# Halving the first weight piece, moving three down products to other banks, and reordering every engine's calls in a cross-attention and FP4 feed-forward kernel

## What was changed

Five things change. The first gate-and-up piece (4 chunks) becomes two pieces of 2 chunks, so gate and up have four pieces and the products themselves keep three banks (`BANKS`). DVE scales the first of these (`w_over_scale(0)`), POOL the others. The low halves of the second chunk group, which POOL made, are all made by DVE. The down products of tiles 5, 6 and 7 go to the three banks of gate and up, and wait for `gate_times_up(7)` in place of the `add_down` before. And the calls of all engines, the loads among them, stand in new orders; with them `h_over_scale(1)` goes from DVE to POOL and the number of `fill_idle` matmuls from 47 to 60. Three sets (`GATED_ON_POOL` and its like) are empty and do nothing.

```diff
-    GU = [(0, 4), (4, 8), (8, CH)]
+    GU = [(0, 2), (2, 4), (4, 8), (8, CH)]
+    BANKS = [(0, 4), (4, 8), (8, CH)]
-    FIRST_CHUNKS = GU[0][1] // 2
+    mag_at = [BANK] + [0] * (GU_PIECES - 1)
-        w_mag = [gu_ps[:, 0:blocks_of[k] * BLOCK] if k < GU_PIECES else ...
+        w_mag = [gu_ps[:, mag_at[k]:mag_at[k] + blocks_of[k] * BLOCK] if k < GU_PIECES else ...
         def down_view(n):
+            if n in DOWN_BANKS:
+                return gu_ps[:, DOWN_BANKS[n] * BANK:DOWN_BANKS[n] * BANK + D]
             return down_ps[:, 0:D]
+        DOWN_BANKS = {5: 0, 6: 1, 7: 2}
-        WLO_ON_POOL = (1,)
+        WLO_ON_POOL = ()
...
+            load_w(1)
             load_w(0)
-            load_rest_of_w()
-            load_ctxT()
-            load_x(0)
-            load_w(1)
-            load_xT(0)
             load_w(2)
             load_w(3)
+            load_ctxT()
+            load_xT(0)
+            load_x(0)
             load_x(1)
-            load_ctx()
+            load_w(4)
+            load_w(5)
             load_x(2)
             load_xT(1)
+            load_ctx()
...
+            def w_over_scale(k):
+                c, _ = chunks_of[k]
+                dve.wait_ge(w_inverted, k + 1)
+                v = rows_of_pairs(w_v[k][:], c)
+                dve.tensor_tensor(v, v, over_pairs(w_inv[:, own(k)], c), ALU.mult).then_inc(w_v_ready[k], 1)
...
             w_block_max(0)
-            w_block_max_of_rest()
+            w_block_max(1)
             w_block_scale(0)
+            w_block_scale(1)
             w_reciprocal(0)
+            w_reciprocal(1)
             w_inverse(0)
-            w_block_max(1)
-            w_block_scale(1)
-            w_reciprocal(1)
+            w_block_max(2)
+            w_inverse(1)
+            w_over_scale(0)
+            w_block_scale(2)
+            w_block_max(3)
+            w_round_up(0)
...
+            def last_tile_read():
+                pe.wait_ge(h_ready[TILES - 1], 1)
             def down(n):
                 if n == 0:
                     pe.wait_ge(zT_saved, PAIRS)
+                elif n in DOWN_BANKS:
+                    last_tile_read()
                 else:
                     pe.wait_ge(rows_ready[n - 1], 1)
...
-            fill_idle(10)
+            fill_idle(20)
             center_ctx()
-            fill_idle(8)
+            fill_idle(3)
             score(0)
-            fill_idle(7)
+            fill_idle(4)
             transpose_tops(0)
+            fill_idle(9)
+            spread_exponents(0)
             transpose_probs(0)
-            spread_exponents(0)
+            fill_idle(3)
             score(1)
...
```

More of the change, by code:

```diff
@@ L98, in xattn_fp4_ffn_kernel @@
         w_v = [sb(f"w_v{k}", [P, blocks_of[k] * BLOCK]) for k in range(PIECES)]
-        w_mag = [gu_ps[:, 0:blocks_of[k] * BLOCK] if k < GU_PIECES else sb(f"w_mag{k}", [P, blocks_of[k] * BLOCK]) for k in range(PIECES)]
+        w_mag = [gu_ps[:, mag_at[k]:mag_at[k] + blocks_of[k] * BLOCK] if k < GU_PIECES else sb(f"w_mag{k}", [P, blocks_of[k] * BLOCK]) for k in range(PIECES)]
         w_grid = [sb(f"w_grid{k}", [P, blocks_of[k] * BLOCK], F16) for k in range(PIECES)]
@@ L175, in xattn_fp4_ffn_kernel @@
         w_maxed, w_scaled, w_reciped = sem("w_maxed"), sem("w_scaled"), sem("w_reciped")
-        w_inverted, w_v_ready, w_mag_ready = sem("w_inverted"), sem("w_v_ready"), sem("w_mag_ready")
+        w_inverted, w_mag_ready = sem("w_inverted"), sem("w_mag_ready")
+        w_v_ready = [sem(f"w_v_ready{k}") for k in range(PIECES)]
         w_sum_ready, w_grid_ready = sem("w_sum_ready"), sem("w_grid_ready")
@@ L197, in xattn_fp4_ffn_kernel @@
         zT_ready, zT_saved = sem("zT_ready"), sem("zT_saved")
-        gu_ready, silu_ready = sem("gu_ready"), sem("silu_ready")
+        gu_ready, silu_ready = sem("gu_ready"), [sem(f"silu_ready{part}") for part in range(2)]
         h_ready = [sem(f"h_ready{n}") for n in range(TILES)]
@@ L394, in w_over_scale @@
                 v = rows_of_pairs(w_v[k][:], c)
-                pool.tensor_tensor(v, v, over_pairs(w_inv[:, own(k)], c), ALU.mult).then_inc(w_v_ready, 1)
+                pool.tensor_tensor(v, v, over_pairs(w_inv[:, own(k)], c), ALU.mult).then_inc(w_v_ready[k], 1)
             def z_over_scale(q):
@@ L479, in _ @@
             z_scale_low(1)
-            z_scale_high(2)
             z_over_scale(1)
-            z_over_scale(2)
+            rstd(1, 2)
             h_over_scale(0)
             rstd(1, 3)
-            scale_times_exponent(0)
-            half_of_down_exponent()
-            scale_times_exponent(1)
-            z_scale_low(2)
-            h_scale_high(0)
-            z_scale_high(3)
+            z_over_scale(2)
+            z_scale_high(2)
+            h_over_scale(1)
+            z_scale_low(2)
+            half_of_down_exponent()
+            h_scale_high(0)
+            h_over_scale(2)
+            scale_times_exponent(0)
+            h_scale_low(0)
+            z_scale_high(3)
+            z_over_scale(3)
+            z_scale_low(3)
+            h_over_scale(3)
+            scale_times_exponent(1)
+            h_scale_high(1)
+            h_scale_low(1)
+            h_scale_high(2)
+            h_over_scale(4)
+            scale_times_exponent(2)
+            scale_times_exponent(4)
+            h_scale_low(2)
+            h_scale_high(4)
             out_factor(0)
+            h_over_scale(5)
+            h_scale_low(4)
             out_factor(1)
[L493 to L507, removed]
+            out_factor(2)
+            h_over_scale(6)
             h_scale_high(5)
-            out_factor(2)
-            out_factor(3)
             scale_times_exponent(5)
             h_scale_low(5)
-            h_over_scale(6)
+            out_factor(3)
             h_over_scale(7)
@@ L621, in _ @@
             squares(0, 0, 1)
+            sum_x(1, 0)
+            sum_x(1, 1)
+            squares(0, 1, 0)
+            exps(0, 1)
             exps(0, 0)
-            exps(0, 1)
-            sum_x(1, 0)
-            squares(0, 1, 0)
+            squares(0, 1, 1)
+            sum_x(2, 0)
             save_probsT(0)
-            sum_x(1, 1)
-            sum_x(2, 0)
             sum_x(2, 1)
-            squares(0, 1, 1)
             squares(0, 2, 0)
             squares(0, 2, 1)
-            w_magnitude(1)
@@ L634, in _ @@
-            sum_x(3, 0)
-            sum_x(3, 1)
+            w_magnitude(2)
+            exps(1, 1)
+            exps(1, 0)
             squares(1, 0, 0)
             squares(1, 0, 1)
-            exps(1, 0)
-            exps(1, 1)
             save_probsT(1)
+            sum_x(3, 0)
             normalise(0, 0)
             normalise(0, 1)
-            save_gu(0)
+            exps(2, 0)
+            w_magnitude(3)
+            exps(2, 1)
+            squares(1, 1, 0)
+            squares(1, 1, 1)
@@ L644, in _ @@
+            save_probsT(2)
+            sum_x(3, 1)
+            z_magnitude(0)
             squares(0, 3, 0)
             squares(0, 3, 1)
[L646 to L650, removed]
+            save_gu(0)
             save_gu(1)
-            save_probsT(2)
-            w_magnitude(3)
             w_magnitude(4)
-            z_magnitude(0)
+            w_magnitude(5)
+            save_zT(0)
             save_gu(2)
+            save_gu(3)
@@ L657, in _ @@
             normalise(1, 0)
+            normalise(1, 1)
+            save_gu(4)
+            save_gu(5)
+            exps(3, 1)
+            exps(3, 0)
             squares(1, 2, 0)
+            silu_of_gate(0, 0)
+            silu_of_gate(0, 1)
+            save_probsT(3)
             squares(1, 2, 1)
[L660 to L664, removed]
+            z_magnitude(1)
+            squares(1, 3, 0)
             normalise(2, 0)
@@ L666, in _ @@
             normalise(2, 1)
[L667 to L675, removed]
+            silu_of_gate(1, 0)
             silu_of_gate(1, 1)
-            silu_of_gate(1, 0)
             save_zT(1)
             h_magnitude(0)
+            squares(1, 3, 1)
             silu_of_gate(2, 0)
+            z_magnitude(2)
@@ L681, in _ @@
+            silu_of_gate(2, 1)
             save_dn(0)
             save_dn(1)
-            silu_of_gate(2, 1)
+            h_magnitude(1)
             normalise(3, 0)
+            normalise(3, 1)
+            silu_of_gate(3, 0)
             save_dn(2)
-            normalise(3, 1)
-            h_magnitude(1)
-            silu_of_gate(3, 0)
             silu_of_gate(3, 1)
@@ L691, in _ @@
             h_magnitude(2)
-            save_dn(3)
-            save_dn(4)
             z_magnitude(3)
             silu_of_gate(4, 0)
+            save_dn(3)
             silu_of_gate(4, 1)
+            save_dn(4)
             save_hT(0, 0)
+            h_magnitude(3)
+            silu_of_gate(5, 0)
             save_hT(0, 1)
-            h_magnitude(3)
+            save_zT(3)
+            silu_of_gate(5, 1)
+            h_magnitude(4)
+            silu_of_gate(6, 0)
             save_hT(1, 0)
             save_hT(1, 1)
```

(263 more changed lines are left out.)

161 lines of the change are left out of this document (45 added, 116 removed).

## What the kernel has to compute

```python
def fp4_quant_dequant(x):                       # along the last dim, BLOCK = 16
    xb = x.reshape(shape[:-1] + (shape[-1] // BLOCK, BLOCK))
    scale = jnp.maximum(jnp.max(jnp.abs(xb), axis=-1, keepdims=True) / 6.0, 1e-12)
    idx = jnp.searchsorted(_MID, jnp.abs(xb / scale))
    return (_GRID[idx] * jnp.sign(xb) * scale).reshape(shape)

def fp4_linear(x, w):                           # x @ w.T, both quantised
    return jnp.einsum('bsk,nk->bsn', fp4_quant_dequant(x), fp4_quant_dequant(w))

# x (16, 512, 256), ctx (16, 64, 256), w_gate and w_up (704, 256), w_down (256, 704), all float32
x = x + softmax(layernorm(x) @ ctx^T) @ ctx
z = layernorm(x)
x = x + fp4_linear(silu(fp4_linear(z, w_gate)) * fp4_linear(z, w_up), w_down)
```

## Baseline

| what | value |
|---|---|
| median of 3 runs | 109.67 us (108.58 to 110.11) |
| the profiled execution | 109.0 us |
| its span, slowest core (all cores) | 106.9 us (105.1 to 106.9) |
| PE matmul busy | 89.1 us, 83% |
| DVE busy | 90.7 us, 85% |
| ACT busy | 67.1 us, 63% |
| POOL busy | 42.7 us, 40% |

### One profiled run, no edit

How to read it: one execution, slowest core, us unless ns; L and a number is a source line. 1 busy time by engine, 2 the same in 40 slices (tenths; PEclk the granted TensorE clock), 3 DMA queues, 4 the chain that set the end, 5 groups by cost and what they waited for, 6 DMA issues and landing times.

```text
span 106.9 us, 1904 instructions; the slowest of 8 cores (105.1 to 106.9 us)
## 1 busy us (share of the span) xinstructions
PE 89.1 (83%) x599; PEld 54.1 (51%) x599; DVE 90.7 (85%) x230; ACT 67.1 (63%) x143; POOL 42.7 (40%) x69
## 2 busy tenths in 40 slices
PE   5983999449999948869796959799999997799980
PEld 2251546125676833524644434448556476576650
DVE  1534899999669999999999999999999999798901
ACT  4016499679749999926799558958176173754230
POOL 6053249647753060090540592920264705710000
PEclk9999769965559999999999999999999999999999
DMA  3999995000000000000000000000000200020211
GB/s 72 228 272 291 280 336 212 0 0 9 3 0 0 0 0 0 0 0 6 0 0 0 0 3 3 0 0 6 0 0 0 104 0 0 0 98 0 101 52 49
DMA packets 2969, 5.69 MB, mean 53 GB/s; under 512 B 336, under 2 KB 720, under 8 KB 2960
## 3 DMA queue, kind: packets, MB, share of 16 engines
q1 hardware_dynamic: 2960, 5.57, 16.9%
HBM read 4.52 MB, written 1.05 MB: 52 GB/s over the span
## 4 chain that ended last, share of the span: by engine, by line
PE 50%; DVE 28%; issue 8%; ACT 6%; DMA 3%; POOL 2%; SPq 0%; DVEq 0%; POOLq 0%
PE gu_ps L1351 17%; PE down_ps L1374 10%; PE down_ps L1377 6%; PE down_ps L1230 4%; PE hT_ps L1362 3%; DMA w_v<-w_gu_dram 3%; DVE h L921 3%; PE mag_ps L1268 3%; PE mag_ps L1249 2%; DVE w_grid L821 2%; POOL w_v L395 2%; ACT hT L599 2%; DVE z_grid L906 2%; DVE z L901 2%; PE hT_ps L1303 2%
## 5 line engine op out<-in xcount | busy, mean ns | idle before, releaser
L1351 PE MATMUL gu_ps<-wgu,zT 128*128 128x512 f16 (+1 forms) x144 | 30.1, 361 | 4.5 <-DVE h L921 3.0
L1351 PEld LDWEIGHTS gu_ps<-wgu,zT 128*128 128x128 f16 x144 | 13.5, 97 | 18.8 <-ACT zT L573 3.0
L408 POOL TENSOR_TENSOR h<-h,h_inv 128x704 f32<-128x704 f32 x7 | 11.0, 1565 | 18.1 <-DVE h_inv L935 18.1
L1374 PE MATMUL down_ps<-wd,hT 128*128 128x256 f16 x88 | 16.7, 274 | 1.2 <-DVE x L997 0.8
L1230 PE MATMUL down_ps<-idle_load 128*128 128x512 f16 x47 | 16.2, 487 | 1.2 <-DVE idle_load L1000 1.2
L599 ACT ACTIVATE hT<-hT_ps 128x640 f16<-128x640 f16 (+1 forms) x16 | 11.5, 755 | 6.4 <-PE hT_ps L1362 6.1
L583 ACT ACTIVATE silu<-gu_ps,gu_exp 128x256 f32<-128x256 f32 (+1 forms) x16 | 8.7, 555 | 9.6 <-PE gu_ps L1351 9.4
L395 POOL TENSOR_TENSOR w_v<-w_v,w_inv 128x1024 f32<-128x1024 f32 (+2 forms) x5 | 9.8, 1974 | 8.1 <-DVE w_inv L766 8.1
L1377 PE MATMUL down_ps<-wd,hT 128*128 128x256 f16 (+1 forms) x48 | 11.4, 273 | 0.0
L389 POOL TENSOR_TENSOR ln_rstd<-ln_vareps,minus_half 128x2 f32<-128x2 f32 x8 | 5.9, 740 | 11.5 <-DVE ln_vareps L731 11.5
L743 DVE TENSOR_REDUCE w_scale<-w_v 128x32 f32<-128x512 f32 (+3 forms) x6 | 5.5, 911 | 5.8 <-DMA w_v<-w_gu_dram 5.8
(11 more groups left out here) (120 smaller groups left out, 177.6 us busy)
## 6 DMA issues: line engine op xcount, KB each, us to landing
x_in<-x_dram SPq DMA_DIRECT2D x4, 256.0 KB, 9.0
xT_in<-xT_dram SPq DMA_DIRECT2D x4, 256.0 KB, 8.8
out_dram<-x SPq DMA_DIRECT2D x3, 256.0 KB, 2.3
w_v<-w_dn_dram SPq DMA_DIRECT2D x2, 352.0 KB, 9.1
w_v<-w_gu_dram SPq DMA_DIRECT2D x2, 256.0 KB, 3.1
w_v<-w_gu_dram SPq DMA_DIRECT2D x1, 512.0 KB, 6.8
w_v<-w_gu_dram SPq DMA_DIRECT2D x1, 384.0 KB, 8.0
out_dram<-x SPq DMA_DIRECT2D x2, 128.0 KB, 1.7
```

The lines of the kernel that those rows point to most:

```text
L408: pool.tensor_tensor(v, v, over_h_blocks(h_inv[:, n]), ALU.mult).then_inc(h_v_ready[n], 1)
L1351: last = pe.matmul(gu_ps[:, a * P:b * P], zT[q][:, t, zh, c, :], wgu[:, wh, c, a * P:b * P], start=(i == 0), stop=(i == len(steps) - 1))
L1374: last = pe.matmul(down_view(n), hT[n % 2][:, ch, :], wd[:, ch, :], start=(ch == 0), stop=(ch == HC - 1))
```

## A guess before measuring

DVE was taken to bound most of the span; -2.9 + 1.2 + 0.6 - 0.8 = -1.9 us on 109.7, with a better packed middle about 107.4. Predicted 107.2 us, 80% between 104.8 and 109.8.

## Timing with the edit

The edit cost 6.6% of the run time.

| | before | after |
|---|---|---|
| median | 109.89 us (108.58 to 110.96, 4 runs) | 117.01 us (116.06 to 117.1, 4 runs) |
| ratio after to before | | 1.066, 95% interval 1.051 to 1.080 |
| span of the profiled core | 106.9 us | 115.1 us |
| DVE busy | 90.7 us | 96.1 us |
| PE busy | 89.1 us | 94.8 us |

The account below looks back on a forecast made before the run.

Parts of the forecast that it names:

- DVE is the bound of most of the span, so its gains move the time: Middle of kernel: DVE is busy 15.61 of 16 us from 30 to 46 and 29.48 of 30 from 58 to 88.
- 2.9 us of DVE's wait for the second large piece go, 1.2 come back through later attention: Start: loading gate and up first frees 2.9 us of DVE's weight wait; both-halves wait and later attention return 1.2.
- DVE's own work grows by 0.6 us net: DVE's list: low half 0.6 us and half-piece scaling about as much added, one tile's scaling, 0.7, handed to POOL.
- The tail gives 0.8 us: Tail: three down products no longer wait for DVE's additions, saving 0.8 us; the last still waits for tile 7's quantisation.
- Something for a better packed middle: Middle of kernel: an unpriced small gain, taking the forecast to about 107.4 us.
- The way to the other side: late x and scores, 110.5 us: First pair's attention: late x slips it and the granted clock 3 us, DVE stands behind scores; chance of slower 0.12.

## Review

### Why the prediction was wrong

The forecast was 107.2 us, faster by 2.7 us; measured was 117.0 us, 7.1 us slower than before (ratio 1.066, 1.051 to 1.080).

**The main cause, which the prediction missed.** The new orders put DVE operations beside POOL's large multiplications that don't run beside them but are held until they end. Seven operations of 0.14 to 0.42 us took 0.6 to 1.7 us, each until POOL's multiplication ended or up to 0.3 us longer: 7.5 us on the slowest core, and 96.1 us of DVE busy in place of 90.7. Seven small moves in the lists of DVE and POOL that end this, all else left as changed, brought the kernel from 117.0 to 108.2 us. Four swaps in the kernel before that only provoke it took that from 109.5 to 114.1 us. The Trainium skill, SBUF — State Buffer, "Who interferes with whom", states the rule: a Vector instruction with two SBUF inputs, or in a 2-port mode such as `tensor_scalar` can enter, takes a port pair that is GpSimd's too, and whoever comes second blocks for the whole instruction. The traces agree on both sides of it: `ln_shift` (two SBUF inputs, 1.38 us for 0.15) and `w_inv` (`tensor_scalar`, 1.46 for 0.19) were held, `w_grid` with one input from PSUM (1.23 us at 24.72 us in the kernel before, inside a multiplication of POOL) and the reductions (0.92 us) were not.

**What made the holds cost more.** Behind two of the held operations DVE made an exponent late, for which TensorE waited 2.5 us on six of the eight cores, and its clock was at 1.2 GHz behind this gap: there the first `gate_times_up` came at 50.4 to 51.8 us. On the other two cores the wait was 0.9 and 1.2 us, as the matmuls before it whose results nobody reads, its fill, took longer (3.2 and 3.0 us for seven in place of 1.7); there the granted clock from 30 to 46 us was 1.00 and 0.99, and the first `gate_times_up` came at 47.2 and 46.9 us, though these cores have the same holds. With the operations of DVE and POOL apart the exponent came 3.5 us earlier and TensorE didn't wait. The Trainium skill, TensorE: Matmul & The Clock Gate, "What's actually happening", has these two levels, set by how busy the engine has been; the traces agree as to the levels (granted clock 0.50 from 31.5 to 38 us on the slowest core, 1.00 from 20 to 30 us).

**A smaller cost that isn't the holds'.** TensorE has a second gap, 2.4 us before the attention product of pair 3, and behind it 18 products took up to 6.3 us in place of 3.7. It stays, at 1.8 to 2.4 us, when the operations of DVE and POOL are moved apart. In ACT's new order the copy that TensorE waits for stands behind a table load of 1.28 us and two activations of 1.0 us together. What the gap costs alone wasn't measured. With fill in both gaps and the holds left as they were the kernel took 112.5 us, 4.5 us less than 117.0; on the slowest core 4.2 us of that came before the first `gate_times_up`, so most belongs to the first gap. As the second gap is also in the kernel that took 108.2 us, this 4.5 us is no share of the 8.8 us between 117.0 and 108.2.

Step by step:

- *DVE is the bound of most of the span, so its gains move the time.* Right, and its losses too.
- *2.9 us of DVE's wait for the second large piece go, 1.2 come back through later attention.* Wrong in size: the waits fell by 0.4 us and not by 2.9. DVE's waits for weights were 5.8 us before and 5.4 after: it now waits 3.6 us for both halves at the start and 1.8 us for the next piece, which it takes at 8.5 us in place of 9.4. Later ctx and x cost little: with the loads back in their old order the kernel took 118.7 us, no gain. Even with the holds moved away the first `gate_times_up` came at 44.2 us as the median of the eight cores, as before, so this step gave nothing where 1.7 us were expected.
- *DVE's own work grows by 0.6 us net.* This is the step that failed worst. It counted operations and took their durations from rows of the kernel before, where the order kept them clear of POOL. It never asked what POOL does at that moment. DVE's busy time grew by 5.4 us. With the operations apart it was 89.7 us, 1.0 less than before, so what the step had wrong is the holds and not the work.
- *The tail gives 0.8 us.* The direction held in the new orders: from the last `gate_times_up` to the end it is 15.5 us in place of 17.2. But the banks alone, with the old orders, gave nothing that can be told from noise (110.2 us, ratio 0.997 to 1.029; 17.0 us). Of the 0.8 us of waiting that this step priced, 0.6 us stand before the product of tile 4, which the change doesn't move. Whether banks and new order need each other or the order does it alone wasn't tried.
- *Something for a better packed middle.* From the first to the last `gate_times_up` the median core took 44.7 us in place of 41.7, and 42.3 us with the operations apart: no gain either way.
- *The way to the other side: late x and scores, 110.5 us.* It had the clock in it, but not what holds DVE, and its price was too small.

Without the holds the change does what was forecast in direction, at a bit over half the size: 108.2 us and a ratio of 0.988 (0.976 to 0.999). That the number comes near is partly luck, as the start gave nothing, the middle became 0.6 us longer, and the gain lies in the tail, where 1.7 us came in place of 0.8.

### What to carry to other kernels

When lists of calls are reordered, durations from the old trace hold only if each DVE operation keeps a compatible neighbour on POOL. Keep DVE's operations with two SBUF inputs and its `tensor_scalar` on float32 from SBUF away from POOL's long multiplications, and give these PSUM-reading, reducing or reciprocal work as company; a small operation of 0.15 us took 1.6 us here. In a trace, look for one instruction of one shape with two durations: the hold counts as busy, so no table of waits shows it. And before a gap of TensorE is put down to a cause, look whether it closes in the run that takes the cause away: of two alike gaps here, only one did.

### What the runs showed of the hardware that was not expected

A held DVE operation appears as busy to the end of POOL's instruction or just behind it: the 128x88 `w_inv` took 0.19 us free and 1.46 us held in the same trace. POOL's own multiplications of a given shape hardly changed: the 128x704 one took 1.68 us both before and with DVE moved apart. A wait of TensorE of 2.5 us was followed by half the clock on six cores, and one of 0.9 or 1.2 us at the same place by the full clock on two; filling this gap and a later one of 2.4 us with 21 matmuls whose results nobody reads was worth 4.5 us of the whole.
